# Gated cross-attention blocks on one core: the maxima transposed from a block of 128 columns, and two kinds of transposition placed last in their half step

### What is the reference?

```python
def xattn(query, key, value, Wq, bq, Wk, bk, Wv, bv, Wo, bo):   # once in each layer
    q = split_heads(query @ Wq.T + bq)
    k = split_heads(key @ Wk.T + bk)
    v = split_heads(value @ Wv.T + bv)
    scores = jnp.einsum('bhqd,bhkd->bhqk', q, k) * inv_sqrt_d
    weights = jax.nn.softmax(scores, axis=-1)
    out = jnp.einsum('bhqk,bhkd->bhqd', weights, v)
    return out.transpose(0, 2, 1, 3).reshape(B, -1, 256) @ Wo.T + bo
...
x = x + jnp.tanh(g_xattn[0]) * xattn0(_layernorm(x), ctx_1024, ctx_1024, ...)
x = x + jnp.tanh(g_ffn[0]) * experts0(_layernorm(x), ...)      # top 2 of 8
x = x + jnp.tanh(g_xattn[1]) * xattn1(_layernorm(x), ctx_1024, ctx_1024, ...)
x = x + jnp.tanh(g_ffn[1]) * bitlinear_ffn1(_layernorm(x), ...)
return x
```

### What was edited?

In `table()`, NT and MT are appended behind the other work of their half step (the RELOADs and what `work_table()` put there) and no longer ahead of it; M stays where it was. The block mp grows from 32 to 128 columns in each of its two buffers; GpSimd sets columns 32 to 127 to zero once at the start, and MT waits for that. MT then transposes all 128 columns into 128 partitions, of which ScalarE reads the first 32, as before.

```diff
@@ table()
-        if half == 0 and G % GH == 1 and 1 < G <= NP * H + 1:
-            out.append(("NT", ((G // GH - 1) % NG,)))
         if 0 <= w < NP * H and w % GH == GH - 1 and half == 1:
             out.append(("M", ()))
-        if 0 < w <= NP * H and w % GH == 0 and half == 0:
-            out.append(("MT", ((w // GH - 1) % NG,)))
         for g, (ahead, s) in enumerate(((1, 15), (1, 18), (1, 25), (0, 1))):
             if slot == 2 * H * p + s and 1 <= p + ahead < NP:
                 out.append(("RELOAD", (p + ahead, g)))
         out += work.get(slot, [])
+        if half == 0 and G % GH == 1 and 1 < G <= NP * H + 1:
+            out.append(("NT", ((G // GH - 1) % NG,)))
+        if 0 < w <= NP * H and w % GH == 0 and half == 0:
+            out.append(("MT", ((w // GH - 1) % NG,)))
@@ build()
-        mp = sb("mp", [P, 2, MP * GH * NT])
+        mp = sb("mp", [P, 2, P])
...
-        POOL_ID, POOL_KS, POOL_HALFS, POOL_VG, POOL_ALL = 2, 3, 6, 7, 10
+        POOL_ID, POOL_KS, POOL_HALFS, POOL_VG, POOL_ALL = 2, 3, 6, 7, 11
@@ GpSimd, init()
+                g.memset(mp[:, :, MP * GH * NT:P], 0.0).then_inc(c_pool, 1)
@@ TensorE, m_transpose()
-                nc.tensor.transpose(o[0:MP * GH * NT, 0:P], mp[:, i % 2, :], identf[:]).then_inc(pe_mt, 1)
+                if due(c_pool, POOL_ALL):
+                    pe.wait_ge(c_pool, POOL_ALL)
+                nc.tensor.transpose(o[:, 0:P], mp[:, i % 2, :], identf[:]).then_inc(pe_mt, 1)
```

### What did one profiled run look like?

One profiled execution on the slowest core, in us unless ns is written; L12 is line 12 of the kernel. 1 busy time (PEld: TensorE's weight loads), 2 busy tenths in 40 slices (PEclk: granted clock), 3 DMA queues, 4 the chain that ended last, 5 costly groups with the idle time before them and its releaser, 6 DMA issues.

```text
span 724.8 us, 10165 instructions
## 1 busy us (share of the span) xinstructions
PE 674.2 (93%) x3612; PEld 331.3 (46%) x3628; DVE 549.9 (76%) x1201; ACT 417.2 (58%) x538; POOL 162.7 (22%) x243
## 2 busy tenths in 40 slices
PE   4899999999999999999999999999999999999878
PEld 2433333454555545454454555544443444444345
DVE  2687997877888778886778877878498849996274
ACT  2247766854345733557335564366876677767755
POOL 6115334531001320122201222023230221031032
PEclk9999999999999999999999999999999999999989
DMA  6958688324210241202412134031722060400001
GB/s 233 258 165 297 189 250 268 89 45 132 45 44 31 46 132 44 45 31 76 113 32 52 40 94 107 4 108 55 175 60 61 1 175 16 89 2 17 1 11 49
DMA packets 39026, 66.74 MB, mean 92 GB/s; under 512 B 5184, under 2 KB 13888, under 8 KB 38720
## 3 DMA queue, kind: packets, MB, share of 16 engines
q1 hardware_dynamic: 38128, 65.57, 32.4%
q10 hardware_dynamic: 848, 0.53, 0.3%
HBM read 38.29 MB, written 27.26 MB: 90 GB/s over the span
## 4 chain that ended last, share of the span: by engine, by line
PE 69%; DVE 16%; ACT 9%; issue 4%; DMA 1%; POOL 1%; SPq 0%; DVEq 0%; ACTq 0%
PE psO L859 12%; PE psS L821 11%; PE psX L772 8%; DVE mx L1317 7%; PE psT L845 6%; PE psX L920 5%; PE psX L896 4%; PE psX L921 4%; PE psX L922 4%; PE psX L792 3%; ACT pt L1103 3%; PE psX L975 2%; PE psX L876 2%; PE psX L805 2%; DVE xs L1464 2%
## 5 line engine op out<-in xcount | busy, mean ns | idle before, releaser
L1103 ACT ACTIVATE pt<-psT 128x1024 f32<-128x1024 f32 x250 | 255.7, 1023 | 204.1 <-PE psT L845 201.7
L1317 DVE TENSOR_REDUCE mx<-psS 128x1 f32<-128x512 f32 x512 | 325.6, 680 | 49.0 <-PE psS L821 48.6
L821 PE MATMUL psS<-ks,qs 48*128 48x512 f32 x512 | 141.3, 499 | 1.9 <-DVE mx L1317 1.8
L859 PE MATMUL psO<-pt,vg 128*32 128x512 f32 x1024 | 138.5, 613 | 0.3 <-ACT pt L1103 0.3
L821 PEld LDWEIGHTS psS<-ks,qs 48*128 48x128 f32 x512 | 55.7, 184 | 130.3 <-issue 72.6
L845 PE MATMUL psT<-qs,ks 50*128 50x512 f32 x500 | 110.5, 412 | 3.0 <-ACT pt L1103 2.5
L1464 DVE SCALAR_TENSOR_TENSOR xs<-psX,coef,xs 128x256 f32<-128x256 f32 x128 | 61.8, 483 | 35.6 <-PE psX L922 32.3
L622 POOL TENSOR_TENSOR parts<-qf,parts 128x512 fp32r<-128x512 f32 x30 | 38.4, 1280 | 119.4 <-ACT parts L1047 119.3
L641 POOL TENSOR_SCALAR lnw<-mv 128x4 f32<-128x4 f32 x14 | 3.2, 227 | 259.4 <-DVE mv L1207 259.4
L920 PE MATMUL psX<-moeh,xh 128*128 128x512 f32 x128 | 57.1, 446 | 1.7 <-DVE xs L1464 1.7
L845 PEld LDWEIGHTS psT<-qs,ks 50*128 50x128 f32 x500 | 50.4, 186 | 16.3 <-ACT pt L1103 11.9
(11 more groups left out here) (142 smaller groups left out, 788.0 us busy)
## 6 DMA issues: line engine op xcount, KB each, us to landing
ks<-kd SPq DMA_DIRECT2D x64, 192.0 KB, 4.1
qs<-qd SPq DMA_DIRECT2D x64, 192.0 KB, 4.7
kd<-parts SPq DMA_DIRECT2D x16, 512.0 KB, 2.8
qd<-parts SPq DMA_DIRECT2D x16, 512.0 KB, 2.7
kd<-parts SPq DMA_DIRECT2D x16, 256.0 KB, 3.4
qd<-parts SPq DMA_DIRECT2D x16, 256.0 KB, 3.4
ctxb<-in_ctxT SPq DMA_DIRECT2D x7, 512.0 KB, 4.1
xs<-in_x SPq DMA_DIRECT2D x4, 512.0 KB, 6.3
```

The lines of the kernel that those rows point to most:

```text
L821: mm(psS[:, i % 3, :], qs[at:at + KR, 2 * g + a, k * P:(k + 1) * P], ks[at:at + KR, 2 * g + a, :], start=True, stop=True).then_inc(pe_s, 1)
L859: i = mm(psO[32 * j:32 * j + 32, :], vg[:, p % 2, k, g * GH + j, :], pt[:, s % RING, j, :], start=k == 0, stop=k == NT - 1, tile_position= ...
L1103: a(pt[:, G % RING, 2 * half:2 * half + 2, :], t_home(n("T")), ACT.Exp, scale=SCALE).then_inc(a_exp, 1)
L1317: v.tensor_reduce(mx[:, w // GH % 2, r, col:col + 1], psS[:, i % 3, :], AX.X, ALU.max).then_inc(v_max, 1)
```

### How fast was the old version?

| what | value |
|---|---|
| median of 3 runs | 725.56 us (723.45 to 727.06) |
| the profiled execution: time / span | 726.6 / 724.8 us |
| TensorE matmul (PE) busy | 674.2 us (93%) |
| VectorE (DVE) busy | 549.9 us (76%) |
| ScalarE (ACT) busy | 417.2 us (58%) |
| GpSimd (POOL) busy | 162.7 us (22%) |
| chain that ended last, by engine | PE 69%, DVE 16%, ACT 9%, issue 4% |
| granted TensorE clock, share of full speed | 0.988 |

### What was predicted before the run?

TensorE was taken to set the pace, busy 93% of the span, losing time to waits in its own program order. 8.5 + 1.2 - 1.5 - 1.5, some 7 us less, gave 718.5 us, range 711 to 725.5.

### What happened to the run time?

The edit saved 0.77% of the run time.

| | before | changed |
|---|---|---|
| median | 725.67 us (723.45 to 729.48) | 720.59 us (717.71 to 723.61) |
| ratio to before, 95% interval | | 0.9923 [0.9898, 0.9947] |
| the profiled execution: time / span | 726.6 / 724.8 us | 719.21 / 717.4 us |
| its mean granted TensorE clock | 0.988 | 0.986 |
| TensorE matmul busy / idle in the span | 674.2 / 50.6 us | 677.0 / 40.4 us |

What follows compares the result with a forecast made beforehand.

Steps and rivals of the forecast that it cites:

- MT's wait of 8.5 us: 22 of 32 transpositions of the maxima wait for VectorE's block mp, 8.5 us in all; nearly all taken off.
- Half of OT's 2.3 us on mt: 7 transpositions of the attention output wait 2.3 us for ScalarE to clear a bank of maxima; about half taken off.
- One to 2 us back: TensorE, freed, runs into VectorE's maxima and expert sums a little sooner; 1 to 2 us allowed as loss.
- The padded block, 1.5 us at most: Weight loads of the maxima's transposition grow from 94 to 140 ns; 32 of them cost 1.5 us at most.
- still fits, barely: In six half steps the maxima's store follows a split's store; in the one shown it still precedes the scores at 105.18 us.
- the forecast's strongest case against itself: Later store lands late; TensorE stops about 2 us, six times or more; about 731 us; chance of slower 0.10.
- the sum of 7 us: Net saving forecast for the whole change: 8.5 + 1.2 - 1.5 - 1.5, some 7 us less.

### Why the time came out as predicted and the reason did not

The forecast of 718.5 us (711 to 725.5) held the measured 720.59 us, but its main step was wrong: the gain was put on the transposition of the row maxima (MT), which would no longer wait for VectorE's block of maxima (mp), and most of it came from the other transposition that moved, that of the finished attention sums (NT), which the forecast's sum left out.

**The main cause.** With NT alone moved behind the other work, the kernel took 718.85 us against 727.03 us, ratio 0.9911 [0.9880, 0.9942], as much as the whole change, 0.9923 [0.9898, 0.9947]. With NT moved in only four of its half steps, those of layer 0 in which a projection and the expert products follow it, it took 722.95 us against 727.09 us, ratio 0.9948 [0.9926, 0.9970], and each of the four half steps fell from about 5.55 to 4.60 us. The two banks of psX, the buffer that these pieces share, go round in the order of the work. NT in front takes the free bank, and the projection gets the one that VectorE, late with the router's weights, has not yet read out: it waits 0.82 us for the expert sums xs. NT behind the expert products finds its bank free: no wait of NT for a bank stands in the list. The Trainium skill, Perfetto Trace Analysis, section Matmuls, says that independent groups of matmuls should rotate through different PSUM banks, so that the read-out of one overlaps the next; the trace agrees: with NT last the sums of 1.00 us run under the projection of 1.98 us. The other 28 places of NT bring the rest. Set beside the profile with only four moved, at the same mean clock of 0.995, the one with all moved is 0.43 to 0.47 us shorter in each of four half steps, 1.8 us in all; each stands two half steps behind one in which NT now follows a projection. Why these are shorter was not taken apart.

**MT's wait of 8.5 us goes (taken off nearly whole).** It went, but the step from wait to time failed. With MT alone moved the kernel took 728.13 us against 727.03 us, ratio 1.0009 [0.9984, 1.0033]. MT needs a bank itself, and behind two transpositions of the normalised attention output (OT) both banks are full: in seven half steps it waits, 5.8 us in all, for ScalarE to copy the first OT out (ont). Another 1.4 us of waits for a bank came behind the projection of the values, and 3.3 us of the scores for the stored maxima. The forecast had asked only whether mp would be ready, not whether a bank would be.

**Half of OT's 2.3 us on mt, ScalarE's copy of the maxima.** All of it went, because MT now stands behind OT; MT's 5.8 us came in its place. In the changed kernel with MT put back ahead of OT in these seven half steps, the time was 716.74 us, ratio 0.9852 [0.9830, 0.9873] to before, so the order chosen there cost 4 to 5 us of the gain. In the other half steps MT's place does gain, some 3 us: at a clock of 0.990 that kernel took 716.57 us, and the one with NT alone moved, on another chip, 719.54 and 720.30 us.

**One to 2 us back, as TensorE runs into the maxima and expert sums sooner.** For the maxima it was 0.3 us (waits of 1.8 us before, 2.1 us after). For the expert sums the sign was wrong: 3.3 + 1.7 us of waits before, none after.

**The padded block, 1.5 us at most.** The weight load grew from 94 to 139 ns as predicted, and the block alone gave a ratio of 1.0021 [0.9998, 1.0043], a loss between nothing and 3 us; the bound of 1.5 us lies inside. It is no source of the gain.

**The store of the maxima behind the store of a projection's parts (the split) "still fits, barely".** It did not in two of the six half steps that the forecast counted, both in problem 0: the scores waited 1.42 and 1.04 us for the maxima. In both the queue held not only the split's two stores but loads, of 0.77 and 1.83 us in the first and of 0.80 us in the second, which the forecast had not counted. So the forecast's strongest case against itself, a stop of about 2 us in six half steps or more, came true in part, 2.5 us in two.

**The clock, not in the forecast.** The kernel before took from 723.1 us at a mean granted clock of 0.995 to 731.3 us at 0.979. Where MT waited 1.82 us behind OT, with TensorE busy for 2.22 of 4 us and with nothing but transpositions around the wait, the clock then stood at 0.50, the lower of its two levels (1.2 of 2.4 GHz), for a stretch of 4 us, and the next output projection took 3.47 us; with MT ahead of OT it stayed at 1.00 and the same projection took 1.89 us. So a wait can cost more than its length: here 1.0 us in its own half step and 3.2 us in the two behind it. The Trainium skill, TensorE: Matmul & The Clock Gate, section What's actually happening, puts it as "the default state is throttled, and activity releases the throttle"; this stretch agrees. At this place the clock falls in all three profiles that have the wait of 1.82 us, and in none of the five others. But not every wait does it: one of 1.04 us for the maxima left the clock at 1.00 in the changed kernel, and one of 1.06 us in the same half step, with MT ahead of OT, came with 0.72. Nor does every fall need one of these waits: half step 15 of problem 1 took 2.62 us at 0.60 in the profile of the kernel before and 1.67 us at 1.00 in that of the changed one; what sets such falls off was not tested.

This bears on the comparison. The executions with MT alone moved had a median clock of 0.984, the kernel before 0.988 and NT alone 0.9925. At equal clock MT alone gains 1 to 2 us (725.54 us at 0.988, where the kernel before took 726.66 to 728.28 us) and NT alone 5 to 6 us (717.34 to 718.16 us at 0.995, before 723.14 and 723.44 us). The two moves together without the block took 718.66 us at 0.988, 8 to 10 us less than before. Part of MT's lower clock is a price of its own waits, as shown above, so the comparison at equal clock flatters it; how much of the rest is chance is not shown.

So the sum of 7 us was near the measured 5 us by luck, as two errors cancelled: a gain by NT, 8 us by the medians and 5 to 6 us at equal clock, that was not in it, and a gain of 8.5 us by MT that was in it and was given back almost whole by new waits and the lower clock behind them.

### What carries over to other kernels?

Where several kinds of work share a few banks in turn, moving one piece changes which bank every later piece gets: for each piece behind the move, ask who still holds its bank, beside asking whether the moved piece's own input is ready. Read the wait list for all waits of the shared buffer and look at what stands just ahead of each; the 3.3 us of the projections for the expert sums stood there, right behind NT, in the trace of the kernel before. A change that removes waits and adds others of the same sum need not be neutral if one of the new ones is long (here one of 1.82 us, with a clock of 0.50 behind it), so look at the longest wait and at the clock of the stretch behind it.

### What was not expected of the hardware?

The time of one and the same program followed the granted clock closely: about 0.5 us for each 0.001 of its mean, 8 us between the executions at 0.995 and those at 0.979. Comparing two kernels of about 0.5% difference needs the clocks of both sides beside the times: the kernel with both transpositions moved and the block left at 32 columns took 713.88 us at 0.995 and 724.23 us at 0.979. And a change can move the clock itself, so the times at equal clock stand beside the medians and do not replace them.
